# Offsets read one tile ahead, TensorE's wait at each group filled with zero products, and the edge weight product in two row halves

## What was changed

`offsets`, split off from `begin_group`, is called for the next group after the scatter of the fourth tile. Before `begin_group`, in the steps below 65 (no second-layer work yet), one or three products with zeros of 512 columns are issued into a PSUM tile that is not in use then. `weights` makes the two tiles of a pair as two products of 64 rows and 224 columns, each into a bank of its own, in place of one of 128 rows and 448 columns whose matrix is half zeros; the double buffer over pairs is gone, and the wait is for all products of the pair before.

```diff
-                    acc=ps(layer, "acc", [128, 4, 4, GWIN]), w=ps(layer, "w_ps", [128, 2, 2, 256]),
+                    acc=ps(layer, "acc", [128, 4, 4, GWIN]), w=ps(layer, "w_ps", [128, 2, 512]),
...
-                                  w[0:TE, pair % 2, :, 0:2 * S].rearrange("p t (w c) -> p t w c", w=2),
+                                  w[0:TE, :, 0:2 * S].rearrange("p t (w c) -> p t w c", w=2),
...
-                        spread(w[0:TE, pair % 2, t, 2 * S:W5].rearrange("p (w c) -> p w c", w=3), 1, 3),
+                        spread(w[0:TE, t, 2 * S:W5].rearrange("p (w c) -> p w c", w=3), 1, 3),
...
             def weights(pair):
                 body, p = divmod(pair, 5)
                 pe.wait_ge(s["hid_act"], 2 * body + (1 if p < 3 else 2))
-                if pair >= 2:
-                    pe.wait_ge(s["products"], 2 * (pair - 1))
-                pe.matmul(w[0:TE, pair % 2, :, 0:W5], hid[:, TE * p:TE * p + TE], b["fc2"][:, :, :],
-                          start=True, stop=True).then_inc(s["w_mm"], 1)
+                if pair >= 1:
+                    pe.wait_ge(s["products"], 2 * pair)
+                for t in range(2):
+                    mm = pe.matmul(w[0:TE, t, 0:W5], hid[S * t:S * t + S, TE * p:TE * p + TE],
+                                   b["fc2"][S * t:S * t + S, t, :], start=True, stop=True)
+                mm.then_inc(s["w_mm"], 1)
+
+            def offsets(g):
+                packed = pe.value_load(e["packed_off"][0:1, g:g + 1])
+                return [nc.s_assert_within(packed // 64 ** k % 64, 0, GWIN - WIN) for k in range(G)]
+
+            def fill_wait(n):
+                for _ in range(n):
+                    pe.matmul(turned_ps[:, :], e["zeros_b"][:, 0:128], e["zeros_b"][:, :], start=True, stop=True)
...
                 pe.wait_ge(s["onehots"], g + 1)
-                packed = pe.value_load(e["packed_off"][0:1, g:g + 1])
-                return [nc.s_assert_within(packed // 64 ** k % 64, 0, GWIN - WIN) for k in range(G)]
...
             pe.wait_ge(s["ready"], 1)
+            off_next = offsets(0)
...
                 if 0 <= step < NG * G:
                     if step % G == 0:
-                        off = begin_group(step // G)
+                        if u + 2 < 0:
+                            fill_wait(1 if step % 2 == 0 else 3)
+                        begin_group(step // G)
+                        off = off_next
                     scatter(step, off[step % G])
+                    if step % G == G - 2 and step // G + 1 < NG:
+                        off_next = offsets(step // G + 1)
```

## The program it belongs to

```python
hid = silu(edge_scalars @ fc_w1 * 0.125)          # 106250 x 64
w = hid @ fc_w2 * 0.125                           # 106250 x 224
w1, w2, w3, w4, w5 = jnp.split(w, [64, 128, 160, 192], axis=-1)
es, ev = h_s[edge_src], h_v[edge_src]             # rows gathered from the node table
mid_s = concat([w1 * es * e0, w4 * einsum('eci,ei->ec', ev, e1) / 3])
mid_v = concat([(w2 * es) * e1, w3 * ev * e0, w5 * cross(ev, e1) / 2])
agg_s, agg_v = segment_sum(mid_s, edge_dst), segment_sum(mid_v, edge_dst)
...
# second layer, from x1 = x + gate(agg): messages from the new node features, summed by source,
# and then an update of every node
```

## Where the time went without the edit

| | before |
|---|---|
| median of three runs | 3879.17 us |
| profiled execution: time, its span | 3879.22 us, 3877.4 us |
| busy share: PE, PEld, DVE, ACT, POOL | 80%, 52%, 62%, 45%, 77% |
| granted TensorE clock, mean | 0.861 |
| weight product (L1108): first and last | 152.9 and 2820.2 us |
| late add (L765): first and last, median of one | 315.1 and 2963.5 us, 1590 ns |
| longest idle before one late add laid to issue, 1000 to 2000 us | 0.3 us |
| weight product (L1108) busy from 150 to 375 us | 55.81 us, 94 records |

### One profiled run, no edit

The page is one execution under the profiler, slowest core; times in us unless marked ns, Lnnn a source line. Parts: engine busy times, 40 slices in busy tenths (PEclk is TensorE's granted clock), DMA queues, the critical chain, the costliest instruction groups (busy, mean ns, idle before and its releaser), DMA issues. The chain is left out here.

```text
span 3877.4 us, 69972 instructions
## 1 busy us (share of the span) xinstructions
PE 3096.0 (80%) x16382; PEld 2018.3 (52%) x16382; DVE 2412.3 (62%) x5801; ACT 1759.5 (45%) x6486; POOL 2992.4 (77%) x2003
## 2 busy tenths in 40 slices
PE   7788787778877777877777777888775898988887
PEld 4466666666666666666655656666552222222222
DVE  4346555555555555555555555555543888888887
ACT  4223333333333323333333333333333888888886
POOL 1246888888888888888888888888875888888887
PEclk9989888888789878878888888877856999999998
DMA  8425655566556556565556565565575111111110
GB/s 228 131 66 118 116 110 111 108 113 115 111 111 114 111 111 114 105 115 113 106 112 111 113 115 113 109 113 108 110 117 84 26 36 26 42 36 42 26 31 15
DMA packets 418707, 369.60 MB, mean 95 GB/s; under 512 B 84920, under 2 KB 373345, under 8 KB 418064
## 3 DMA queue, kind: packets, MB, share of 16 engines
q0 software_dynamic: 159552, 136.26, 25.1%
q1 hardware_dynamic: 255216, 216.53, 21.8%
q10 hardware_dynamic: 3552, 12.34, 0.8%
HBM read 238.50 MB, written 126.42 MB: 94 GB/s over the span
## 5 line engine op out<-in xcount | busy, mean ns | idle before, releaser
L765 POOL DMA_INDIRECT sums<-msg_late,idx_now x831 | 1365.3, 1643 | 271.8 <-issue 219.9
L753 POOL DMA_INDIRECT gathered<-table,src_i x831 | 867.0, 1043 | 404.8 <-issue 289.1
L1125 PEld LDWEIGHTS acc<-hot,msg 128*96 128x96 f32 (+1 forms) x6680 | 832.1, 196 | 482.3 <-issue 469.3
L1125 PE MATMUL acc<-hot,msg 128*96 128x64 f32 (+1 forms) x6680 | 837.7, 277 | 209.3 <-issue 151.9
L1022 ACT ACTIVATE msg_late<-msg_ps 128x160 f32<-128x160 f32 x831 | 249.1, 300 | 1428.4 <-PE msg_ps L1151 1339.9
L819 DVE TENSOR_TENSOR msg<-w_ps,gathered 128x256 f32<-128x256 f32 x418 | 177.0, 424 | 1012.8 <-DMA gathered<-table,src_i 654.6
L1406 ACT ACTIVATE y_terms<-ym,sums_in 125x64 f32<-125x64 f32 x3200 | 680.3, 462 | 128.0 <-PE ym L1484 127.2
L1151 PE MATMUL msg_ps<-window,turned_sb 80*128 80x160 f32 x1662 | 484.6, 379 | 32.3 <-ACT turned_sb L1028 26.3
L1108 PE MATMUL w_ps<-fc,hid 128*128 128x448 f32 x836 | 488.5, 673 | 0.6 <-ACT hid L1006 0.6
L1144 PE MATMUL turned_ps<-same,hot_late 128*80 128x128 f32 x1662 | 373.8, 312 | 0.0
L1342 POOL TENSOR_TENSOR half<-terms 125x1024 f32<-125x1024 f32 x100 | 235.6, 2356 | 138.7 <-DVE terms L1547 131.5
(11 more groups left out here) (191 smaller groups left out, 4319.3 us busy)
## 6 DMA issues: line engine op xcount, KB each, us to landing
src_rows<-in_src SPq DMA_DIRECT2D x167, 320.0 KB
window<-maps SPq DMA_DIRECT2D x831, 50.0 KB
maps<-maps SPq DMA_DIRECT2D x50, 390.6 KB
es<-in_edge_t SPq DMA_DIRECT2D x84, 192.0 KB
gathered<-table,src_i POOLq DMA_INDIRECT x831, 2.8
sums<-msg_late,idx_now POOLq DMA_INDIRECT x831
sums<-zeros ACTq DMA_DIRECT2D x24, 500.0 KB, 4.4
es<-in_edge_t SPq DMA_DIRECT2D x84, 128.0 KB
```

Of the source, the lines that this page charges most:

```text
L753: pool.indirect_dma_start(gathered[:, n % BT, :], None, d["table0"][:, :], bass.IndirectOffsetOnAxis(ap=e["src_i"][:, n:n + 1], axis=0)) \
L765: pool.indirect_dma_start(d["sums1"][t % TABLES][:, :], bass.IndirectOffsetOnAxis(ap=e["idx_now"][:, g % 3, k:k + 1], axis=0), msg_late[:, ...
L1125: mm = pe.matmul(acc[0:m, c, :, ds(off, WIN)], msg[:, n % MSGS, col:col + m], hot[:, g % 2, k, 1:5, :], start=False, stop=(k == G - 1), sk ...
```

## Forecast, written ahead of the run

GpSimd was taken to pace the long middle and TensorE's serial order the lead-in; there 11 us for offsets, 15 for halves and 1 for zero fills sum to 27 us, giving 3852 us, range 3836 to 3869.

## Measured

Run time went down by 0.58%.

| | before | after |
|---|---|---|
| median | 3877.61 us (11 runs, 3862.39 to 3889.31) | 3850.51 us (11 runs, 3839.60 to 3867.07) |
| ratio | | 0.9942, 95% interval 0.9926 to 0.9957 |
| profiled execution: span | 3877.4 us | 3845.9 us |
| granted TensorE clock, mean | 0.861 | 0.810 |
| late add: first and last | 315.1 and 2963.5 us | 288.5 and 2931.5 us |

The account below looks back on a forecast made before the run.

Parts of the forecast that it names:

- Where the change counts: Lead-in before the first late add: TensorE's serial order paces 14 groups, savings there count whole; the GpSimd-paced middle gains nothing.
- The offsets, priced at 11 us: Lead-in, before each group's first scatter: 1.21 us at 14 groups, 17 us together, two thirds counted as gain, 11 us.
- The two row halves, priced at a gain of 15 us: Lead-in weight products: 0.6 us saved for each of 36 pairs, 21 us, counted as 15 us.
- The zero products, priced at 1 us: Lead-in: zero fills fit in the accumulator's wait and may keep the clock up, counted as 1 us.
- One weight buffer as the danger: Lead-in: TensorE and VectorE alternate, stalling 1.5 us at each of 36 pairs; about 3890 us; slower by over 0.2%: 0.04.
- The other half of that danger: Lead-in: the offset load is merely moved, adding to the alternation; together about 3890 us; slower by over 0.2%: 0.04.

## Looking back

### Why the time came out as predicted, and why three of its terms did not

The cause of the measured gain (27 us, ratio 0.9942) is that TensorE no longer stands idle for 1.21 us, waiting for the column offsets, at the heads of the groups of five tiles in the lead-in (the time before GpSimd's first late add). With that part of the change alone the kernel took 3851.30 us, against 3850.51 us with the whole change; the first late add came at 290.2 us instead of 315.1 us. The other two parts, the weight product in two row halves and the zero products in TensorE's wait, together gave nothing: the halves took time, and the zero products gave it back.

**Where the change counts: right.** The prediction said that GpSimd paces the middle (815.57 us busy and 606 fixed gaps of 0.30 us in 1000 us), so that only what TensorE saves before the first late add counts, and counts whole. After the change that add came 26.6 us earlier and the median was 27.1 us lower, while in the middle TensorE was busy 836.09 instead of 790.02 us per 1000 us without any effect on GpSimd.

**The offsets, priced at 11 us: too small by half.** The prediction took 14 stalls of 1.21 us, 17 us, and kept a third of them as merely moved. Its 11 us agree with the fall of idle time in the kernel with the offsets alone, 11.2 us, but by luck: the trace of the kernel before has 12 such stalls with 14.5 us, the new place of the read keeps only 1.3 us of them, and some 2 us of other waits came instead. The step that failed is that the clock wasn't priced: busy time fell by 13.7 us more, for the same number of products, since the granted clock of the lead-in went from 0.85 to 0.93. Idle and busy time together make the measured 24.9 us. Before, the 1.21 us stood behind a wait of 1.51 us for ScalarE; at the first such place a scatter behind them took 1.44 us and the weights 1.81 us, and with the 1.21 us gone 0.84 and 0.97 us.

**The two row halves, priced at a gain of 15 us: wrong in sign.** The sum itself had a slip (1.19 less 0.5 us is 0.69 us, not 0.6, and 25 us for 36 pairs, not 21). The price of the product by itself was not far off: 0.65 us a pair instead of 1.02 at the full clock, where 0.5 was expected. That is a factor of 1.57. (The Trainium skill's page "TensorEngine Tiling (Array Packing)", Overview, gives up to 2 times for contractions of at most 64 rows; the trace agrees in kind.) But the step from there to the lead-in failed twice. It took the saving of the product as a saving of the stream: at full clock a scatter, the weights and the next scatter take 2.14 us with the halves and 2.16 us with the long product, as the scatters on both sides of the halves each take about 0.1 us longer. And it took the clock as given: with the halves alone the kernel took 3947.66 and 3973.85 us in its two faster runs, 71 and 97 us more than before, and in its lead-in a scatter took 1.65 us instead of 0.84 to 0.94. With halves and offsets but no zero products it was 3910.54 us, at a clock of 0.55 in the lead-in. Even beside the zero products they gained nothing and probably cost: with only the halves taken back the changed kernel took 3842.43 us, 8 us less (the intervals just overlap), at a clock of 1.00 in the lead-in instead of 0.94.

**The zero products, priced at 1 us: too small, because their worth hangs on the rest.** Alone they gave nothing (3874.38 us, ratio 0.9992). On top of the offsets they gave about 9 us (3851.30 to 3842.43, at the edge of the noise), and on top of offsets and halves 60 us (3910.54 to 3850.51). In the change as it was made, most of what the zero products do is to make good what the halves cost.

**One weight buffer as the danger: wrong.** The prediction named the alternation of TensorE and VectorE, which one buffer for the weights and the wait for the whole pair before might bring, as the strongest way to a slower kernel. With that wait alone put in, the kernel took 3872.06 us, ratio 0.9997: it is free. The other half of that danger, that the reading of the offsets would only move, came to 1.3 us. The real danger lay in the same part of the change, but in the clock, and was not named.

So 27 us expected and 27.1 measured is an agreement of the sum, not of its terms: 11 + 15 + 1 stands against about 25 for the offsets, -8 for the halves beside the fill, and +9 for the fill beside the offsets (the last two by differences of medians, each uncertain by some microseconds). What stays open is why the halves lower the clock. It isn't their wait (free beside the long product, and 0.2 us in all where the halves ran without zero products), and it isn't more idle time of TensorE (with halves and offsets 184.23 of 196.70 us were busy at a clock of 0.55). No run here separates the two products running side by side from there being less for the array to do, or either from the weights' new place in PSUM (a bank for each tile), which came with the halves. Nor does a run show why the scatters beside the halves take 0.1 us longer.

### What to carry to other kernels

Price a change on TensorE at both of its clock levels: here a product that is 0.37 us shorter made the products around it nearly twice as long where the clock fell, and the kernel about 2% slower. Read a product's price from the start of what stands before it to the start of what follows, and not from its own duration: of the 0.37 us, 0.02 were left. Read what an engine needs for its next instructions while work is still queued before it; 14.5 us of such pauses cost 24.9 us, as the clock fell with them. And run the parts of a combined change apart even when the whole meets its forecast: here one of three parts brought all of the gain, and another probably took 8 us of it.

### What the runs showed that was not expected

- The granted clock stayed low while TensorE was almost without idle time: 0.50 from 170 to 190 us with 19.54 of 20 us busy (halves and offsets, no fill), against 1.00 from 200 to 250 us with 44.09 of 50 us busy (offsets and fill, no halves). The chip has two levels here, 1.2 and 2.4 GHz, and here the busier stretch had the lower one. (Slower products also fill more of the time, so the busy share is in part a result of the clock.)
- A record of the granted clock can be wrong over long stretches. In the kernel with the halves alone the window from 200 to 300 us says 1.00, while up to about 287 us a scatter takes 1.65 us and the weights 1.12 us, as where 0.50 is recorded in the kernel with halves and offsets but no fill. There the durations decide.
- The kernel with the halves alone also scatters more: 3947.66, 3973.85, 4013.56 and 4035.40 us in four runs, with a mean granted clock of 0.790, 0.768, 0.754 and 0.740, in the same order. The kernel before stays within 3866.73 to 3883.28 us over 13.
